# Local attention of a fused decoder kernel: query blocks of 32 instead of 64, probabilities of a head pair side by side, value rows at four alignments, other idle products

## The diff under test

Blocks of 32 queries.

QS goes from 64 to 32, so that a block of 32 queries sees exactly 64 keys. Scores of 128 queries are written as four tiles of 32 partitions and 64 columns for each head of a pair (TILES gives the order), and the two heads of a pair lie side by side in one tile of 128 columns, which one transpose turns; the zeroed columns are gone. A turned tile has one head's 64 keys on partitions 0 to 63 and the other's on 64 to 127, so the values have to stand, for each head of a pair, at the four alignments of the key window: V_OWN serves two of the eight cases, V_MOVED (two alignments) and V_THIRD the rest, moved with eight DMAs a unit. The step strings are new throughout, with T0 and T1 where T0 to T3 stood, and L_PK has two buffers of the size of the four before. keep_warm gets 13 products instead of 1 ahead of the first turn of units 0 and 1, and 2 products in some steps of the first cross attention after the stage.

```diff
-        QS = 64
+        QS = 32
         QSPAN = QS + WIN
...
-        V_OWN, V_EARLY = [MOEW[:, k * NT * NH * DH:(k + 1) * NT * NH * DH].rearrange("p (t h e) -> p t h e", t=NT, h=NH)
-                          for k in range(2)]
+        V_OWN = MOEW[:, 0:NT * NH * DH].rearrange("p (t g v m e) -> p t g v m e", t=NT, g=2, v=2, m=4)
+        V_MOVED = MOEW[:, NT * NH * DH:2 * NT * NH * DH].rearrange("p (t a g m e) -> p t a g m e", t=NT, a=2, g=2, m=4)
         l1_const, w_qkv, w_ff, w_qks = sem("l1_const"), [sem("w_qkv0"), sem("w_qkv1")], sem("w_off"), sem("w_qks")
         c = carver()
         L_TAB0 = c(4 * NT * DH)
         L_QT = c(NPAIR * T).rearrange("p (h n) -> p h n", h=NPAIR)
         L_KT = c(NPAIR * (WIN + T)).rearrange("p (h n) -> p h n", h=NPAIR)
         L_CX = c(NPAIR * TS).rearrange("p (h n) -> p h n", h=NPAIR)
-        L_P = [c(4 * NTS * P).rearrange("p (v q n) -> p v q n", v=2, q=2 * NTS) for _ in range(2)]
-        L_PK = [c(2 * NTS * P).rearrange("p (v t n) -> p v t n", v=2, t=NTS) for _ in range(4)]
+        L_P = [c(2 * NTS * 2 * QSPAN) for _ in range(2)]
+        L_PK = [c(2 * NTS * P).rearrange("p (x n) -> p x n", x=2 * NTS) for _ in range(2)]
+        V_THIRD = c(NT * NH * DH // 2).rearrange("p (t g m e) -> p t g m e", t=NT, g=2, m=4)
         L_NM, L_SM, L_RS = [[c(4 * NTS) for _ in range(2)] for _ in range(3)]
         L_SS, L_RN = c(2 * NTS * 8), c(2 * NTS * 8)
-        PROJ_AT = 4 * NT * DH + NPAIR * (2 * T + WIN + TS) + 4 * 4 * NTS * P + 12 * 2 * NTS + 4 * NTS * 8
+        PROJ_AT = 4 * NT * DH + NPAIR * (2 * T + WIN + TS) + 2 * 2 * 4 * P + NT * NH * DH // 2 + 6 * 4 * NTS + 4 * NTS * 8
...
         STEPS = {
-            "pe": "0P0 0P1 0P2 0P3 0P4 0P5 0P6 0P7 0P8 0P9 1P0 1P1 0S0 1P2 1P3 1P4 1P5 1P6 0S1 1P7 1P8 1P9 2P0 2P1 "
...
+            "pe": "0P0 0P1 0P2 0P3 0P4 0P5 0P6 0P7 0P8 0P9 1P0 1P1 1P2 0S0 1P3 1P4 1P5 1P6 0S1 1P7 1P8 1P9 2P0 2P1 "
+                  "2P2 0T0 2P3 1S0 0T1 2P4 2P5 0C0 0C1 1S1 2P6 2P7 2P8 2P9 3P0 3P1 3P2 1T0 3P3 1T1 1C0 1C1 2S0 2F0 "
...
-        SCORES = PS[:, S_BANK:S_BANK + 2, 0:2 * NTS * QSPAN].rearrange("p v (q z) -> p v q z", q=2 * NTS)
+        SCORES = PS[:, S_BANK:S_BANK + 2, 0:2 * NTS * QSPAN].rearrange("p v (x z) -> p v x z", x=2 * NTS)
 
         def seen(m):
-            return L_P[m][:, :, :, WIN:P]
+            return L_P[m].rearrange("p (x z) -> p x z", x=4 * NTS)
 
         def by_query(x):
-            return x.rearrange("p (v q o) -> p v q o", v=2, o=1).to_broadcast([P, 2, 2 * NTS, QSPAN])
+            return x.rearrange("p (x o) -> p x o", o=1).to_broadcast([P, 4 * NTS, QSPAN])
+
+        def values(v, r, t, g, m):
+
+            if r % 2 == 0:
+                return V_MOVED[half(v), t, r // 2, g, m, :]
+            return V_OWN[half(v), t, g, v, m, :] if r == 1 + 2 * v else V_THIRD[half(v), t, g, m, :]
 
         def proj_bank(u, p):
             return PROJ[((NJ + NP) * u + p) % 3]
@@ -1010,26 +1013,28 @@
         def sub(r, size):
             return slice(r * size, (r + 1) * size)
 
+        TILES = ((0, 0), (1, 1), (0, 2), (1, 3), (0, 1), (1, 0), (0, 3), (1, 2))
+
         def l1f_tensor(pe):
             ln2_tensor(pe, LN_L1F, X)
-            pe.wait_ge(p_pre, 5)
+            pe.wait_ge(p_pre, 4)
 
             def attend(u, what, n):
                 g, b = u % 2, stream(u)
-                k = 4 * u + n
                 if what == "S":
                     step = 2 * u + n
                     if step:
                         pe.wait_ge(p_max, 2 * step)
-                    for v, r in ((0, 0), (1, 1), (0, 1), (1, 0)):
-                        bands = Q_BANDS[half(v), b or r, :].rearrange("p (q z) -> p q z", q=1).to_broadcast([QS, 2, NTS * QSPAN])
-                        pe.matmul(PS[sub(r, QS), S_BANK + v, 0:2 * NTS * QSPAN], IDB[half(v), half(v)], bands,
+                    for v, r in TILES:
+                        bands = Q_BANDS[half(v), 1 if b or r else 0, :].rearrange("p (q z) -> p q z", q=1).to_broadcast([DH, 2, NTS * QSPAN])
+                        one = DH * v + QS * (r % 2)
+                        pe.matmul(PS[sub(r, QS), S_BANK + v, 0:2 * NTS * QSPAN], IDB[half(v), one:one + QS], bands,
                                   start=True, stop=False, skip_group_check=True)
                     if n == 0:
                         pe.wait_ge(p_tev, NJ * (u + 1))
                     for q in range(2):
                         for t in range(NTS):
-                            for v, r in ((0, 0), (1, 1), (0, 1), (1, 0)):
+                            for v, r in TILES:
                                 k0 = b * TS + t * P + r * QS
                                 h = 4 * g + 2 * n + q
                                 mm = pe.matmul(PS[sub(r, QS), S_BANK + v, sub(q * NTS + t, QSPAN)], L_QT[half(v), h, k0:k0 + QS],
@@ -1037,29 +1042,29 @@
                     mm.then_inc(p_s, 1)
                 elif what == "T":
 
-                    pe.wait_ge(p_nrm, 2 * u + n // 2 + 1)
-                    if k:
-                        pe.wait_ge(p_pte, k)
-                    for c in range(2 * NTS):
-                        mm = pe.transpose(PS[:, PT_BANK, sub(c, P)], L_P[n // 2][:, c // NTS, n % 2 * NTS + c % NTS, :], IDF[:, :])
+                    pe.wait_ge(p_nrm, 2 * u + n + 1)
+                    if 2 * u + n:
+                        pe.wait_ge(p_pte, 2 * u + n)
+                    for x in range(2 * NTS):
+                        mm = pe.transpose(PS[:, PT_BANK, sub(x, P)], L_P[n][:, sub(x, P)], IDF[:, :])
                     mm.then_inc(p_pt, 1)
                 elif what == "C":
 
 
-                    pe.wait_ge(p_pte, 4 * u + 2 * n + 2)
+                    pe.wait_ge(p_pte, 2 * u + n + 1)
                     if n == 0:
-                        pe.wait_ge(p_early[g], 32 * (u // 2 + 1))
+                        pe.wait_ge(p_early[g], 128 * (u // 2 + 1))
                     if g == 0 and n == 0 and u > 0:
                         pe.wait_ge(p_y, 2 * (u // 2 - 1) + 3)
                     elif g == 1:
                         pe.wait_ge(p_cx, 2 * u + n - 1)
                     for j in range(2):
                         for t in range(NTS):
-                            for r in range(2):
+                            for r in range(P // QS):
                                 for v in range(2):
-                                    values = (V_EARLY, V_OWN)[r][:, NTS * b + t, 8 * g + 4 * n + 2 * j + v, :]
-                                    mm = pe.matmul(PS[half(v), PV_BANK + n, j * TS + t * P + r * QS:j * TS + t * P + (r + 1) * QS], values,
-                                                   L_PK[2 * n + j][:, v, t, sub(r, QS)], start=True, stop=True, skip_group_check=True)
+                                    o = j * TS + t * P + r * QS
+                                    mm = pe.matmul(PS[half(v), PV_BANK + n, o:o + QS], values(v, r, NTS * b + t, g, 2 * n + j),
+                                                   L_PK[n][half(v), NTS * j + t, sub(r, QS)], start=True, stop=True, skip_group_check=True)
                     mm.then_inc(p_pv, 1)
 
...
             if u < 2 and p < NP + NJ:
-                keep_warm(pe, (1, 1)[u], bank=7)
+                keep_warm(pe, 13 if p == NP else 1, bank=7)
...
-                k = 4 * u + n
                 if what == "X":
                     act.wait_ge(p_max, 2 * (2 * u + n) + 2)
-                    act.activation(seen(n), seen(n), ACT.Exp).then_inc(p_exp, 1)
+                    act.activation(L_P[n], L_P[n], ACT.Exp).then_inc(p_exp, 1)
                 elif what == "T":
-                    act.wait_ge(p_pt, k + 1)
+                    act.wait_ge(p_pt, 2 * u + n + 1)
                     if u > 0:
-                        act.wait_ge(p_pv, 2 * (u - 1) + n // 2 + 1)
-                    act.activation(L_PK[n].rearrange("p v t n -> p (v t n)"), PS[:, PT_BANK, :], ACT.Copy).then_inc(p_pte, 1)
+                        act.wait_ge(p_pv, 2 * (u - 1) + n + 1)
+                    act.activation(L_PK[n].rearrange("p x n -> p (x n)"), PS[:, PT_BANK, :], ACT.Copy).then_inc(p_pte, 1)
...
-                act.activation(V_OWN[:, NTS * b + p - NJ, 8 * g:8 * g + 8, :],
-                               PS[:, proj_bank(u, p), :].rearrange("p (h d) -> p h d", d=DH), ACT.Copy).then_inc(p_v, 1)
+                act.activation(V_OWN[:, NTS * b + p - NJ, g, :, :, :],
+                               PS[:, proj_bank(u, p), :].rearrange("p (m v d) -> p v m d", m=4, v=2), ACT.Copy).then_inc(p_v, 1)
...
-                    dve.tensor_reduce(L_NM[n].rearrange("p (v q) -> p v q", v=2), SCORES, AX, ALU.max, negate=True).then_inc(p_max, 1)
+                    dve.tensor_reduce(L_NM[n].rearrange("p (v x) -> p v x", v=2), SCORES, AX, ALU.max, negate=True).then_inc(p_max, 1)
                     if u > 0:
-                        dve.wait_ge(p_pt, 4 * (u - 1) + 2 * n + 2)
+                        dve.wait_ge(p_pt, 2 * (u - 1) + n + 1)
                     dve.wait_ge(p_max, 2 * k + 1)
```

(31 more changed lines are left out.)

## What the kernel has to compute

```python
def _L1_ffn_ref(x, Wqkv, q_scale, k_scale, Wo, ln_g, ln_b, W1, b1, W2, b2):
    DIM, DEPTH, HEADS, DIM_HEAD, WINDOW, QK_SCALE = 128, 6, 16, 64, 32, 8.0
...
    def local_attention(q, k, v):
        b, h, n, d = q.shape
        w = WINDOW
        nw = n // w
        bq = q.reshape(b, h, nw, w, d)
...
        bk2, bv2 = (look(bk), look(bv))      # the window before and the own one: 64 keys
...
        mask = (it < jb) | (it > jb + w) | (jb == -1)
        sim = jnp.einsum('bhwie,bhwje->bhwij', bq, bk2) * QK_SCALE
        sim = jnp.where(mask, -jnp.finfo(sim.dtype).max, sim)
        attn = jax.nn.softmax(sim, -1)
        out = jnp.einsum('bhwij,bhwje->bhwie', attn, bv2)
        return out.reshape(b, h, n, d)

    def attn_layer(x, Wqkv, qs, ksc, Wo):
        b, n, _ = x.shape
        q, k, v = jnp.split(x @ Wqkv, 3, -1)
...
        q = l2norm(q) * qs
        k = l2norm(k) * ksc
...
        out = local_attention(q, k, v)
        return out.transpose(0, 2, 1, 3).reshape(b, n, INNER) @ Wo
...
    for i in range(DEPTH):
        x = attn_layer(shift_tokens(x), Wqkv[i], q_scale[i], k_scale[i], Wo[i]) + x
        x = ffn_layer(shift_tokens(x), ln_g[i], ln_b[i], W1[i], b1[i], W2[i], b2[i]) + x
```

## Baseline

| | us |
|---|---|
| time before, median of 3 | 801.21 (799.6 to 803.77) |
| the profiled execution: its own time | 802.39 |
| its span, slowest core (core 2) | 800.6 |
| spans of the 8 cores | 791.9 to 800.6 |
| granted clock of the cores | 0.977 to 0.991 |

### Its profile

One profiled execution on the slowest core, in us unless ns is written; L12 is line 12 of the kernel. 1 busy time (PEld: TensorE's weight loads), 2 busy tenths in 40 slices (PEclk: granted clock), 3 DMA queues, 4 the chain that ended last, 5 costly groups with the idle time before them and its releaser, 6 DMA issues.

```text
span 800.6 us, 16995 instructions; the slowest of 8 cores (791.9 to 800.6 us)
## 1 busy us (share of the span) xinstructions
PE 748.7 (94%) x6607; PEld 529.3 (66%) x6608; DVE 533.2 (67%) x960; ACT 502.0 (63%) x891; POOL 373.1 (47%) x429
## 2 busy tenths in 40 slices
PE   8999898699999999999999999998989999899998
PEld 6764495566665766576567656665767888756677
DVE  3869555578769778976997598769771643347322
ACT  2654413477778877786778688778764675435353
POOL 3044304678477856866675778478731100000000
PEclk9999989889999999999999999999997999999999
DMA  7600000113023202321222222112152000400000
GB/s 205 193 2 0 1 2 0 27 34 104 18 54 98 82 4 78 94 61 44 68 64 61 54 61 61 61 53 55 27 175 106 1 1 28 184 1 1 1 1 7
DMA packets 21547, 43.44 MB, mean 54 GB/s; under 512 B 7677, under 2 KB 10972, under 8 KB 20060
## 3 DMA queue, kind: packets, MB, share of 16 engines
q1 hardware_dynamic: 21468, 42.36, 18.1%
HBM read 31.21 MB, written 0.13 MB: 39 GB/s over the span
## 4 chain that ended last, share of the span: by engine, by line
PE 71%; DVE 17%; ACT 4%; issue 4%; POOL 2%; DMA 0%; SPq 0%; DVEq 0%; POOLq 0%; ACTq 0%
PE PS L1083 11%; PE PS L1061 6%; PE PS L1044 6%; PE PS L1100 5%; PE PS L1573 5%; PE PS L1584 5%; PE PS L160 5%; PE PS L1089 4%; PE PS L1035 3%; DVE ARENA L1248 3%; PE PS L117 2%; DVE ARENA L1213 2%; DVE ARENA L1209 2%; DVE ARENA L1251 2%; DVE ARENA L603 2%
## 5 line engine op out<-in xcount | busy, mean ns | idle before, releaser
L1328 POOL TENSOR_TENSOR ARENA<-ARENA 128x256 f32<-128x256 f32 x192 | 135.5, 729 | 43.5 <-DVE ARENA L1248 43.1
L1083 PE MATMUL PS<-WQKV,Y 128*128 128x512 f32 x288 | 144.4, 606 | 0.7 <-DVE ARENA L1248 0.7
L1248 DVE TENSOR_TENSOR ARENA<-PS,ARENA 128x1024 f32<-128x1024 f32 x96 | 116.6, 1214 | 22.2 <-ACT ARENA L1173 21.0
L144 POOL TENSOR_TENSOR LN_R<-LN_S,NHALF 128x2 f32<-128x2 f32 (+1 forms) x32 | 21.6, 683 | 225.9 <-DVE LN_S L139 225.9
L1306 POOL TENSOR_TENSOR ARENA<-ARENA 128x768 f32<-128x768 f32 x48 | 70.0, 1472 | 71.9 <-DVE ARENA L1218 71.9
L1335 POOL TENSOR_TENSOR ARENA<-ARENA 128x512 f32<-128x512 f32 x96 | 97.2, 1044 | 9.7 <-ACT ARENA L1166 8.6
L1136 ACT ACTIVATE ARENA<-PS 128x512 f32<-128x512 f32 x96 | 57.3, 597 | 38.4 <-PE PS L1044 38.0
L1044 PEld LDWEIGHTS PS<-IDF,ARENA 128*128 128x128 f32 x384 | 42.1, 142 | 49.8 <-POOL ARENA L1306 23.6
L1173 ACT ACTIVATE ARENA<-PS 128x512 f32<-128x512 f32 x96 | 56.5, 599 | 26.4 <-PE PS L1083 23.8
L1187 ACT ACTIVATE ARENA<-PS 128x512 f32<-128x512 f32 x96 | 53.4, 604 | 23.4 <-PE PS L1089 23.3
L1044 PE MATMUL PS<-IDF,ARENA 128*128 128x128 f32 x384 | 61.6, 284 | 5.4 <-POOL ARENA L1306 4.5
(11 more groups left out here) (343 smaller groups left out, 1466.5 us busy)
## 6 DMA issues: line engine op xcount, KB each, us to landing
WQKV<-L1F_qkv SPq DMA_DIRECT2D x12, 768.0 KB, 4.7
MOEW<-MOEW SPq DMA_DIRECT2D x36, 256.0 KB, 3.3
MOEW<-L2F_w SPq DMA_DIRECT2D x4, 1024.0 KB, 7.3
MOEW<-L3F_w SPq DMA_DIRECT2D x4, 1024.0 KB, 6.0
WO<-L1F_wo SPq DMA_DIRECT2D x6, 512.0 KB
W<-L1F_w SPq DMA_DIRECT2D x6, 341.0 KB
MOEW<-MOEW SPq DMA_DIRECT2D x12, 128.0 KB, 3.2
MOEW<-L0F_g SPq DMA_DIRECT2D x1, 1024.0 KB, 6.8
```

Source lines behind the costliest of these rows:

```text
L1083: pe.matmul(PS[:, proj_bank(u, p), :], tokens(i % NS)[:, t * P:(t + 1) * P], W_QKV[:, g, q, :], start=True, stop=True).then_inc(p_proj, 1)
L1248: dve.tensor_tensor(L_T12[p % 2].rearrange("p k (h d) -> p k h d", h=8), raw, both, ALU.mult).then_inc(p_t12, 1)
L1328: ins = pool.tensor_tensor(qk[:, :, v, :], t1[:, :, v, :], t2[:, :, 1 - v, :], ALU.add)
```

## Timing with the edit

The edit cost 2.6% of the run time.

| | before | changed |
|---|---|---|
| median, us | 801.99 (799.6 to 803.77, 4 runs) | 823.9 (822.21 to 829.41, 4 runs) |
| ratio | | 1.0265, 95% interval 1.0234 to 1.0296 |
| spans of the 8 cores, us | 791.9 to 800.6 | 804.6 to 822.2 |
| granted clock of the cores | 0.977 to 0.991 | 0.966 to 0.996 |

The account below looks back on a forecast made before the run. The prediction took TensorE to bound the changed stretch (busy 151.6 of 160 us). Transposes -21, scores +9, values +10, idle time -8 and clock -2 summed to -12 us, so 789 us, range 768 to 825.

Parts of the forecast that it names:

- Transposes: TensorE's transposes: 8 of 16 removed a unit, 192 fewer at 0.11 us each, 21 us saved.
- Scores: TensorE's score products: twice as many, 64 columns on eight tiles at 12 ns, 48 x 0.2 = 9 us added.
- Values: TensorE's value products: twice as many, of 32 columns at 18 ns, 24 x 0.4 = 10 us added.
- The prediction's rival: Small products keep a pitch set by pair or weight load: scores +29, values +23, total 827 us; chance of slower 0.33.
- Idle time: TensorE's waits: shorter rows on other engines and two evictions fewer a unit take 8 of some 24 us off.
- Clock: Idle products may hold TensorE's clock at the ramp, 2 us saved.

Follow-up runs that it names:

- the second measurement of the changed kernel: The changed kernel measured again without any edit, beside the kernel before on that chip: median 826.0 us, against 803.7 us.

## Review

### Why the change made the kernel slower

**The main cause: a value product costs the load of its weights, and there are twice as many.** With queries in blocks of 32, the values (weights of 64 columns, one for each value dimension of a head) are loaded for each 32 queries instead of each 64. A unit's 64 product instructions took 2.02 us before and its 128 take 3.85 us now, 30 ns each in both, although each now streams half the columns (32 instead of 64): 24 x 1.83 = 44 us more of the engine that is busy 94 to 95% of the span. With weights of 32 columns and everything else as changed, a product took 17 ns, so it isn't a fixed time for each product. Cutting the value products in two in the kernel before, and nothing else, made it 45 us slower on cores of equal clock (839.0 against 794.2 us). Halving their number in the changed kernel, with 64 streamed columns each, took it from 809.0 to 780.3 us, 14 us below the kernel before.

The 30 ns is half the time of a pair: two products on two tiles start together and the next two 58 ns later. The Trainium skill (TensorE: Matmul & The Clock Gate, LDWEIGHTS) has a load take its columns divided by 1.2 GHz, which gives 53 ns for 64 and 27 for 32. The traces agree within 7 ns: a pair every 58 ns for 64 columns, every 34 ns for 32. That the time is the load's own, and not another cost of a tile that is 64 columns wide, no run here parts.

**The sum, term by term, at equal clock.** The prediction was 21 us off for half the transposes, 9 on for the scores, 10 on for the values, 8 off for idle time, 2 off for the clock: 12 us faster, 789 us.

- Transposes: as predicted. Four still take 0.60 us, and there are 192 fewer, 21 us at 0.11.
- Scores: 64 products of 64 columns on eight tiles take 0.84 us where 32 of 96 columns on four took 0.83. The 9 us were not there. A product comes every (0.84 - 0.22) / 63 = 10 ns, less than the estimated 12.
- **Values: the step that failed.** The pace was put at 18 ns, because 30 ns was read as 64 columns streamed and thought to shrink with them; 10 us were allowed and 44 came. The kernel before could not tell the two readings apart: products of 256 columns follow each other every 216 ns in its trace (16 in 3.45 us), so 64 streamed columns take about 54 ns a tile, and that is also about what the load of 64 columns of weights takes. The prediction's rival, in which small products keep a pitch set by the pair or its weight load (22 ns for values, 19 for scores), gave 827 us. That is near the result by luck: its 29 us for the scores did not come, and its 23 us for the values were half of the 44.
- Idle time: the size came, the reason given did not carry it alone. TensorE was idle for 33 us of 480 before and is for 22 now, 10 less. But with value products as many as before, and the same shorter rows on the other engines, it was idle for 38. So much of the 10 us goes with the work that the value products added: the engine that is busy longer waits less for the others.
- Clock: a miss. The idle products were to bring 2 us; the slowest core lost 7 to 10 us beside the work, as told below.

So -21 + 0 + 44 - 10 = +13 us, and cores of equal clock are 14.5 us slower (809.0 against 794.5), or 12 by another measurement (806.3). With value products as many as before the kernel is 14 us faster, near the predicted 12; but it gets there by another sum, 21 us of transposes less and some 5 us of idle time more.

**The rest, 7 to 10 us, goes with the clock.** The slowest core lost 22 us, the cores of equal clock 12 to 14.5. The slowest core was granted 0.967 on average, before 0.977; between the changed kernel's own cores, 0.996 and 0.967 go with 804.6 and 822.2 us, 0.6 us for each thousandth, which makes about 6 us of that.

Where the clock goes inside the stage can be read too, and it leads to the number of instructions, 23,277 instead of 16,995. The chain of waits of the slowest core at 283 us, and the stretches of 5 us around it (length, busy PE, PEld, DVE, ACT, POOL, granted clock, DMA share):

```profile
284.38 0.99 PE PS L1066 x29
285.36 1.49 issue
286.86 3.37 PE PS L1066 x99
```

```profile
280.00:285.00 5.00, 5.00 (x184) 4.21 (x182) 4.13 (x9) 3.69 (x6) 0.00 (x0) 1.00 0.76 190
285.00:290.00 5.00, 3.51 (x112) 3.40 (x108) 2.46 (x5) 0.63 (x1) 2.64 (x3) 0.95 0.09 34
290.00:295.00 5.00, 5.00 (x19) 2.84 (x16) 1.30 (x2) 2.28 (x5) 0.67 (x1) 0.71 0.00 0
```

In the midst of the value products TensorE waits 1.49 us for nothing that the profile shows. A packet of instructions (283.3 to 285.7 us) lands just before; it took 2.4 us where nearly all others take 0.9 to 1.4, beside a load of weights that kept the DMA engines 76% busy. Behind the gap the clock falls to 1.2 GHz. Between 190 and 590 us the eight cores of the changed kernel have 18 such falls, together 3 to 17 us of each core, and every one follows directly on a gap of 1.0 to 1.9 us that ends 1.1 to 1.7 us behind an instruction packet; of 20 such gaps of 1 us and more, 18 were followed by a fall. In the second measurement of the changed kernel it is all 15 falls, and 15 of 17 gaps. The kernel before has no such gap and no fall in that time, though it has gaps of 1.2 us of another kind, and the changed kernel's own gaps of 1.26 us behind a layer norm are followed by none. The traces thus suggest that the late instructions bring the clock down; it is not shown, as no run took these gaps alone away. The idle products are not behind it: with the idle products as they were before, the clock was lower still, at most 0.975 on any core.

**A wait that isn't one.** The chain of waits after the change names DMA of the output weights for 3 to 4 us in four of the six layers, and the eight moves of the values do delay that load on its queue by 5 us (each takes 0.62 us to issue, 382.11 to 387.48 us in one layer). But the feed forward product named there belongs to the layer before, whose weights had long landed; its other wait, for ScalarE's scaled input (390.60 to 391.2 us), ends just before the product starts (391.34). The attribution is the profile's way to name the last increment of one semaphore. No run took the moves away, so what they cost is not measured; the kernel with value products as many as before has all of them and is 14 us faster, so they aren't the loss.

### What to carry to other kernels

A matmul of this kernel had two prices, the columns it streams and the columns of weights it loads, and where the two were equal the trace showed only one number. Before blocks are made smaller, hold apart which operand is reloaded: work that shrinks with the block must be bought on the streamed side, and splitting the streamed side of a product whose load already takes as long only adds loads. If one term rests on a reading that the kernel can't settle, price both readings; splitting the products in the old kernel, five lines, would have told it.

### What the runs showed of the hardware

- Score products on eight tiles (weights 64x32, 64 moving columns, fp32) came every 10 ns, each with its own load. The Trainium skill (TensorE: Matmul & The Clock Gate, Back-to-back issue gap) puts a floor of about 25 ns under products of 1 to 64 columns; these products on different tiles went below it, and the measurement decides.
- TensorE seems to outrun its instructions here. With value products at 17 ns, 22 us of gaps on one core ended 1.2 to 1.7 us after a packet of instructions had landed; at the changed kernel's 30 ns it was 3 to 6 us, and in the kernel before, with half as many products, next to none. The Trainium skill (Runtime: NRT & Kernel Launch, Instruction fetch mechanics) calls the cost of crossing a block of instructions mostly hidden. The trace of the kernel before agrees, with at most 0.5 us of such gaps a core; with products at 17 ns it was not hidden, and of the 42 us of work that narrower weights saved, 16 reached the time. That the packets cause the gaps is read from their times alone; no run changed the packets.
- Whether value products on four tiles instead of two would be served faster stays open. A variant of the changed kernel that spread them so gave no time.
